# Conditioned residual stack on eight cores: vectors gathered as 64 rows and spread by products, biases summed in PSUM, x turned on TensorE

**Profile.** The page is one execution under the profiler, slowest core; times in us unless marked ns, Lnnn a source line. Parts: engine busy times, 40 slices in busy tenths (PEclk is TensorE's granted clock), DMA queues, the critical chain, the costliest instruction groups (busy, mean ns, idle before and its releaser), DMA issues.

```text
span 165.9 us, 2303 instructions; the slowest of 8 cores (161.3 to 165.9 us)
## 1 busy us (share of the span) xinstructions
PE 136.2 (82%) x796; PEld 104.3 (63%) x796; DVE 119.7 (72%) x211; ACT 64.3 (39%) x129; POOL 93.8 (57%) x117
## 2 busy tenths in 40 slices
PE   0934699769999968799699999999998998998470
PEld 0832346146459757789599878689886566966210
DVE  0007919996699999976953679196875898996783
ACT  4009465546451781350844431352240512361020
POOL 6375057946774505398999975085884300670390
PEclk9995589975899999999999999999999999999965
DMA  0899988997339789050000000000000000002003
GB/s 4 261 227 349 324 264 267 288 330 302 139 26 267 280 237 380 19 190 0 4 0 0 0 4 0 0 0 4 2 0 0 0 0 0 4 0 91 35 0 126
DMA packets 7438, 18.35 MB, mean 111 GB/s; under 512 B 866, under 2 KB 1378, under 8 KB 7428
## 3 DMA queue, kind: packets, MB, share of 16 engines
q1 hardware_dynamic: 5188, 9.18, 17.5%
q0 software_dynamic: 2048, 8.93, 17.0%
q10 hardware_dynamic: 192, 0.11, 0.3%
HBM read 17.17 MB, written 1.05 MB: 110 GB/s over the span
## 4 chain that ended last, share of the span: by engine, by line
PE 35%; DVE 26%; POOL 18%; issue 11%; DMA 6%; ACT 2%; DVEq 0%; POOLq 0%
PE bank L1283 8%; PE bank L1297 6%; PE bank L1430 6%; POOL work L459 6%; DMA w_land<-in_w_rows,rows_t 6%; PE bank L1466 4%; PE bank L1276 3%; DVE vj L947 3%; PE bank L1444 3%; DVE wg_r L861 2%; POOL wtemp_r L431 2%; DVE work L1039 2%; POOL w_land L326 2%; DVE work L1078 2%; POOL ln_land L400 2%
## 5 line engine op out<-in xcount | busy, mean ns | idle before, releaser
L1283 PE MATMUL bank<-x2h,wg_r 128*128 128x256 f32 x192 | 24.6, 284 | 3.4 <-DVE bank L994 1.9
L1283 PEld LDWEIGHTS bank<-x2h,wg_r 128*128 128x128 f32 x192 | 23.4, 188 | 4.8 <-DVE bank L994 2.0
L459 POOL TENSOR_TENSOR work<-work 128x448 f32<-128x448 f32 (+6 forms) x28 | 22.8, 814 | 3.6 <-DVE work L1039 1.5
L1297 PE MATMUL bank<-w_land,work 128*128 128x512 f32 x32 | 18.4, 723 | 2.3 <-DMA w_land<-in_w_rows,rows_t 2.3
L1039 DVE TENSOR_TENSOR work<-bank,work 128x512 f32<-128x512 f32 (+7 forms) x32 | 13.2, 450 | 7.7 <-POOL work L459 4.8
L411 POOL TENSOR_TENSOR work<-work,scal 128x1 f32<-128x1 f32 x8 | 2.5, 311 | 28.5 <-DVE work L1082 17.8
L1430 PE MATMUL bank<-gh,amath 128*128 128x512 f32 x48 | 13.3, 409 | 1.0 <-DVE work L1039 1.0
L326 POOL DMA_INDIRECT w_land<-in_w_rows,rows_t x8 | 8.2, 1030 | 9.3 <-PE bank L1297 7.1
L1050 DVE TENSOR_TENSOR w_land<-bank,blend_n 128x512 f32<-128x512 f32 x16 | 10.9, 689 | 3.4 <-PE bank L1430 3.4
L1297 PEld LDWEIGHTS bank<-w_land,work 128*128 128x128 f32 x32 | 7.0, 234 | 10.0 <-issue 10.0
L1466 PE MATMUL bank<-wout_r,x2h 128*128 128x512 f32 x48 | 12.2, 400 | 0.8 <-DVE work L1104 0.8
(11 more groups left out here) (172 smaller groups left out, 295.6 us busy)
## 6 DMA issues: line engine op xcount, KB each, us to landing
work<-in_L_cond_Wg SPq DMA_DIRECT2D x2, 1024.0 KB, 12.8
work<-in_x SPq DMA_DIRECT2D x4, 256.0 KB, 8.0
work<-in_xT SPq DMA_DIRECT2D x4, 256.0 KB, 8.0
work<-in_L_cond_Wsoma SPq DMA_DIRECT2D x1, 1024.0 KB, 8.7
w_land<-in_L_cond_Wtemp SPq DMA_DIRECT2D x1, 1024.0 KB, 7.2
w_land<-in_L_cond_Wout SPq DMA_DIRECT2D x1, 1024.0 KB, 9.9
gamma_beta_t<-in_gamma_beta SPq DMA_DIRECT2D x1, 512.0 KB, 8.1
out<-work SPq DMA_DIRECT2D x2, 256.0 KB, 2.1
```

The source lines that it names most:

```text
L459: g_.tensor_tensor(dst, dst, src, ALU.add).then_inc(S["acc_ready"], 1)
L1283: ins = mm(dst, weight[:, w_part, first_block + a, o * P:(o + 1) * P], act[:, x_part, a], start=(not onto and a + w_part + x_part == 0), s ...
L1297: ins = mm(ROWS[b % 2][:, :], xT[:, b % 2, a], w0_land[:, b % 2, a * C:(a + 1) * C], start=(a == 0), stop=(a == CC - 1))
```

**Timings so far.**

| what | value |
|---|---|
| time, median of 3 runs | 168.5 us (167.98 to 175.58) |
| profiled execution: span of its slowest core, core 7 | 165.9 us (cores 161.3 to 165.9) |
| TensorE matmul / weight load busy | 136.2 us / 104.3 us |
| VectorE / GpSimd / ScalarE busy | 119.7 us / 93.8 us / 64.3 us |
| HBM read / written | 17.17 MB / 1.05 MB |
| chain that ended last | TensorE 35%, VectorE 26%, GpSimd 18%, issue 11%, DMA 6% |

**Reference program.**

```python
def _L0_cond_ref(x, subject_id, weight, bias):          # 8 subjects
    return jnp.einsum('bnh,boh->bno', x, weight[subject_id]) + bias[subject_id][:, None, :]

def _L1_cond_ref(x, ids, W1, b1, W2, b2, gamma, beta):  # 10 languages, hidden width 128
    h = jax.nn.relu(jnp.einsum('bsh,bha->bsa', x, W1[ids]) + b1[ids][:, None, :])
    y = x + jnp.einsum('bsa,bah->bsh', h, W2[ids]) + b2[ids][:, None, :]
    return layernorm(y) * gamma[ids][:, None, :] + beta[ids][:, None, :]

x = x + _L0_cond_ref(x, itok_B_0_7, L0_weight, L0_bias)
x = x + _L1_cond_ref(x, itok_B_0_8, W1, b1, W2, b2, gamma, beta)
x = x + _L2_cond_ref(x, ...)   # gates, gelu, four decaying traces, Wout, layernorm * gamma + beta
x = x + _L3_cond_ref(x, ...)   # Laplacian and logistic term
```

**Patch.** The turned x is no longer loaded: TensorE turns x (`x_turn`) and ScalarE copies it. The bias leaves the gathered weight table. All vectors of a core (four for each item, two for the last layernorm) are gathered once, as 32 rows in two copies on 64 partitions; the second copy is replaced by its rounding remainder, so that one product with a chosen column of an identity pattern spreads a vector over all rows (`spread_ln`) or adds it into the sum in PSUM (`add_row`). The ids are loaded as one row and spread by a product with ones. The last two items get their own homes for gamma and beta. The order of work changes on every engine and in the loads.

```diff
 (loads, SyncE)
-            load_row_ids()
             load_ids()
-            load_x(0)
             load_x(1)
-            load_xT(0)
+            load_x(2)
+            load_x(0)
+            load_matrix(WG_X)
             load_matrix(WG_CTX)     # now waits for w0_loaded_0_0
-            load_xT(1)
-            load_xT(2)
-            load_wn1()
             load_x(3)
-            load_x(2)
-            load_xT(3)
-            load_matrix(WG_X)
-            load_matrix(SOMA)
             load_matrix(TEMP)
-            load_gamma_beta()
+            load_wn1()
+            load_matrix(SOMA)
             load_matrix(OUT)
 (GpSimd)
-            def table_rows():
-                pool.wait_ge(S["ids_loaded"], 16)
-                g_.tensor_scalar(rows_t[:, :, :], ids_t[:, :, :], P, None, ALU.mult).then_inc(S["rows_made"], 1)
-...
+            def gather_vectors():
+                pool.wait_ge(S["vec_rows_made"], 1)
+                g_.indirect_dma_start(vec_raw[:, :], None, vec_rows,
+                                      bass.IndirectOffsetOnAxis(ap=vec_row[:, :], axis=0)).then_inc(S["vec_loaded"], 16)
-            def x_plus_b0(b):
-                pool.wait_ge(S[f"w0_loaded_{b % 2}_1"], 16 * (b // 2 + 1))
-                pool.wait_ge(S[f"x_loaded_{b}"], 16)
-                g_.tensor_tensor(xs[:, b], xs[:, b], w0_land[:, b % 2, CC * C:(CC + 1) * C], ALU.add).then_inc(S["xb0_ready"], 1)
-            def x1_plus_b2(b):
-                wait_ln(b, 0)
-                pool.wait_ge(S["x1_ready"], b + 1)
-                g_.tensor_tensor(ln_part(b, 0), ln_part(b, 0), xs[:, b], ALU.add).then_inc(S["xb2_ready"], 1)
             def x1_plus_beta(b):
-                wait_ln(b, 2)
+                pool.wait_ge(S["ln_made"], 2 * b + 2)
                 pool.wait_ge(S["x1_ready"], b + 1)
...
+            make_pick()
+            make_identity()
             make_row_numbers()
-            make_ln_pick()
-            gather_ln_rows()
-            make_identity()
-            table_rows()
             make_iotas()
             gather_w0(0, 0)
+            gather_vectors()
             gather_w0(0, 1)
+            gather_w1(0)
             gather_w0(1, 0)
-            gather_w1(0)
             gather_w0(1, 1)
-            gather_w1(1)
             gather_w0(2, 0)
-            x_plus_b0(0)
+            x1_plus_beta(0)
             gather_w0(2, 1)
...
 (ScalarE)
+            def copy_ln(n):
+                act.wait_ge(S["ln_spread"], n + 1)
+                if n in LN_AFTER_L0:
+                    act.wait_ge(S["l0_done"], 2 * LN_AFTER_L0[n] + 2)
+                if n == 4:
+                    act.wait_ge(S["x2_ready"], 1)
+                a_.activation(spread_home(n), ln_bank(n)[:, :], ACT.Copy).then_inc(S["ln_made"], 1)
+            def x_turned(b):
+                act.wait_ge(S["x_turned"], b + 1)
+                a_.activation(xT[:, b], TURNS[b % 2][:, :].rearrange("p (a t) -> p a t", a=CC), ACT.Copy).then_inc(S["xT_ready"], 1)
 (VectorE)
+            def table_rows():
+                ...
+                dve.wait_ge(S["ids_loaded"], 16)
+                v_.tensor_copy(ids_f[:, :], ids_row[:, :]).then_inc(S["ids_cast"], 1)
+                dve.wait_ge(S["row_no_f_made"], 1)
+                dve.wait_ge(S["ids_spread"], 1)
+                v_.scalar_tensor_tensor(rows_t[:, :], ids_ps, float(P), row_no_f[:, :].to_broadcast([P, 2 * NB]),
+                                        ALU.mult, ALU.add).then_inc(S["rows_made"], 1)
+                ...
             def x1_row(b):
                 dve.wait_ge(S["l0_done"], 2 * (b + 1))
-                dve.wait_ge(S["xb0_ready"], b + 1)
                 v_.tensor_tensor(xs[:, b], ROWS[b % 2][:, :], xs[:, b], ALU.add).then_inc(S["x1_ready"], 1)
             def y_row(b):
...
-                dve.wait_ge(S["xb2_ready"], b + 1)
-                v_.tensor_tensor(xs[:, b], ROWS[b % 2][:, :], ln_part(b, 0), ALU.add).then_inc(S["y_ready"], 1)
+                v_.tensor_tensor(xs[:, b], ROWS[b % 2][:, :], xs[:, b], ALU.add).then_inc(S["y_ready"], 1)
 (TensorE)
+            def add_row(dst, q):
+                return mm(dst, pick_r[:, q:q + 1].to_broadcast([2 * LO, P]), vec_r[:, :], start=False, stop=True)
+            def ids_broadcast():
+                pe.wait_ge(S["ones_made"], 1)
+                pe.wait_ge(S["ids_cast"], 1)
+                mm(ids_ps, ones_row[:, :], ids_f[:, :], start=True, stop=True).then_inc(S["ids_spread"], 1)
+            def x_turn(b):
+                pe.wait_ge(S[f"x_loaded_{b}"], 16)
+                ...
+                turn(TURNS[b % 2], xs[:, b]).then_inc(S["x_turned"], 1)
             def l0(b, half):
...
+                if half:
+                    if b == 0:
+                        pe.wait_ge(S["pick_made"], 1)
+                        pe.wait_ge(S["vec_lo"], 1)
+                    ins = add_row(ROWS[b % 2][:, :], VECS * b)
                 ins.then_inc(S["l0_done"], 1)
             def adapter(b):
                 pe.wait_ge(S["h_ready"], b + 1)
-                mm(ROWS[b % 2][:, :], hT, w1_land[:, b % 2, CC * H1 + 1:NW1], start=True, stop=True).then_inc(S["l1_done"], 1)
+                mm(ROWS[b % 2][:, :], hT, W1_AT[b][:, CC * H1 + 1:NW1], start=True, stop=False)
+                add_row(ROWS[b % 2][:, :], VECS * b + 1).then_inc(S["l1_done"], 1)
-            def spread_ln(b, part):
...
+            def spread_ln(n):
+                ...
+                mm(ln_bank(n)[:, :], pick_r[:, spread_row(n):spread_row(n) + 1].to_broadcast([2 * LO, P]), vec_r[:, :],
+                   start=True, stop=True).then_inc(S["ln_spread"], 1)
+            ids_broadcast()
+            x_turn(0)
+            blend_turn()
+            x_turn(1)
+            warm_up(2)
+            x_turn(2)
+            warm_up(1)
             warm_up(0)
-            warm_up(1)
-            blend_turn()
-            warm_up(2)
-            spread_ln(0, 0)
-            spread_ln(0, 1)
             l0(0, 0)
+            spread_ln(0)
             l0(0, 1)
...
```

More of the change, by code:

```diff
@@ L34, in cond_resid_kernel @@
     HALF = CC // 2 * C
-    assert w0_rows_0.shape[1] == HALF and w0_rows_1.shape[1] == HALF + C and w1_rows.shape[1] == NW1 and ln_rows.shape[1] == 3 * C
+    VECS = 4
+    N_PICK = VECS * NB + 2
+    LO = 32
+    assert w0_rows_0.shape[1] == HALF and w0_rows_1.shape[1] == HALF and w1_rows.shape[1] == NW1 and vec_rows.shape[1] == C
+    assert row_ids.shape[0] == 2 * LO and N_PICK <= LO
     with ExitStack() as ctx:
@@ L142, in cond_resid_kernel, with ln_part, spread_row, spread_home @@
         R1 = work[:, plan["prod"][0]:plan["prod"][0] + CC * C].rearrange("p (a c) -> p a c", a=CC)
[L144 to L148, removed]
+        def ln_part(b, part):
+            if b % 2 == 0:
+                return buf("soma1")[:, part * C:(part + 1) * C]
+            n = b - 1 + part
+            return buf("xT")[:, n * C:(n + 1) * C]
+        W0_AT = 2 * [w0_land[:, 0], w0_land[:, 1]]
+        W1_AT = 2 * [w1_land[:, 0], w1_land[:, 1]]
+        N_SPREAD = 2 * NB + 2
+        LAST_SPREAD = 2 * NB
+        LN_AFTER_L0 = {2: 0, 3: 1, 6: 2, 7: 3}
+        def spread_row(n):
+            return VECS * (n // 2) + 2 + n % 2 if n < LAST_SPREAD else VECS * NB + n - LAST_SPREAD
+        def spread_home(n):
+            return ln_part(n // 2, n % 2) if n < LAST_SPREAD else gamma_beta_t[:, (n - LAST_SPREAD) * C:(n - LAST_SPREAD + 1) * C]
         R2, R3 = (w0_land[:, n, 0:CC * C].rearrange("p (a c) -> p a c", a=CC) for n in range(2))
@@ L208, in cond_resid_kernel, with ln_bank @@
         hT_ps = B_A1[:, 0:T]
+        ids_ps = B_A1[:, 0:2 * NB]
+        TURNS = bank[6:8]
+        def ln_bank(n):
+            return (HALVES if n < 6 else RING)[n % 2]
         ident_ready = sem("ident_ready")
@@ L238, in load_ids @@
             def load_ids():
[L239 to L248, removed]
+                sp.dma_start(ids_row[:, :], ids.rearrange("(o n) -> o n", o=1)).then_inc(S["ids_loaded"], 16)
             def load_x(b):
@@ L318, in gather_w0 @@
             def gather_w0(b, half):
-                pool.wait_ge(S["rows_made"], 2)
                 if b >= 2:
                     pool.wait_ge(S["l0_done"], 2 * (b - 2) + half + 1)
[L323 to L327, removed]
+                else:
+                    pool.wait_ge(S["rows_made"], 1)
@@ L357, in make_identity, with make_pick @@
                                  pattern=[[-1, P]], channel_multiplier=1).then_inc(ident_ready, 1)
[L359 to L365, removed]
+            def make_pick():
+                g_.memset(pick_raw[:, :], 0.0).then_inc(S["pick_step"], 1)
+                for n, off in enumerate((0, -LO)):
+                    pool.wait_ge(S["pick_step"], n + 1)
+                    g_.affine_select(out=pick_raw[:, :], in_=pick_raw[:, :], compare_op=ALU.not_equal, fill=1.0, base=off,
+                                     pattern=[[-1, N_PICK]], channel_multiplier=1).then_inc(S["pick_step"], 1)
             def make_iotas():
@@ L586, in relu @@
```

(172 more changed lines are left out.)

399 lines of the change are left out of this document (173 added, 226 removed).

**Forecast.** The prediction took the kernel as bound by TensorE once under way and by its loads before that. Its terms, -4.4 - 4.5 - 1.0 + 3.7 = -6.2 us, gave 162.3 us, with 157.5 to 167.0 as the range.

**After the run.**

| | before | after |
|---|---|---|
| time, median of 4 runs each, us | 168.24 (165.86 to 175.58) | 159.76 (158.93 to 161.95) |
| profiled execution: slowest core, us | 165.9 (core 7) | 157.4 (core 0) |
| all cores, us | 161.3 to 165.9 | 154.8 to 157.4 |
| HBM read, MB | 17.17 | 13.09 |

A forecast was written before the change was run, and what follows sets the result against it.

The forecast's parts named there:

- The opening is bound by loads: From 10 to 40 us: TensorE idles 5.0 and 2.6 us in two 10 us stretches, DMA engines 98% busy, clock 0.59 and 0.78.
- The first product comes 4.4 us earlier: Opening, first product of TensorE: it starts at 13.5 us in place of 17.9, counted as -4.4 us.
- The gaps behind and the low clock: TensorE's idle gaps of 2.6 us (30 to 40 us) and 3.3 us (60 to 70), and low clock: 4.5 us back.
- TensorE pays 7.1 us more: Added turns (4.5 us) and vector products (7.8 less 5.2 us) on TensorE: 7.1 us more, of which 3.7 count.
- The new order wins 1 us at the end: End of the kernel: the new order of work may win 1 us.
- The rival: Opening: first gather lands as late as before, no gap closes, 3.7 us and ScalarE's copies count: about 172 us; slower, chance 0.07.

**Why the forecast of 162.3 us was near, and which of its steps failed.**

The main cause of the 8.5 us is the new order of work from about 54 us on, and the forecast had it at 1 us. With that order put back alone on the four computing engines, the kernel took 164.8 us in place of 159.8: 5.0 us (4.0 on the median core), and the ratio to the kernel before went from 0.955 [0.949, 0.961] to 0.983 [0.974, 0.992]. In the new order VectorE starts the fourth item's second layernorm ahead of chunk terms that wait for TensorE, at 61.5 us in place of 69.9; its x2 comes at 68.1 us in place of 74.4, and TensorE's stop of 2.3 us for it, with half clock behind it on most cores, is gone. That accounts for the 3.1 us won ahead of the first state product; what wins the 1.4 us behind it was not traced. From the first gate product to the end the kernel with the old late order takes as long as the kernel before, less 2.2 us of work that the changed one does earlier. The late order was split only once: with GpSimd alone left in the new order the kernel took 168.3 us.

The remaining 3.5 us belong to the opening: a first product 1.4 us earlier on the median core, and 2.2 us more work of TensorE in the same time before the first gate product, with 0.6 us of idle time in place of 2.7 and a granted clock of 1.00 in place of 0.81. No single run isolates them as a sum. What the runs show is how thin they are: 1 MB of unused bias columns in the gathers cost 4.1 us (about 1 on the median core), and the bias columns together with GpSimd's additions 7.4 us (167.2 us). Those 7.4 us are more than the opening won and no share of the 8.5: the new load order has the fourth x behind the gate matrix, TensorE waits 5.4 to 6.8 us for it with the wider gathers, and the stretch from the first layer-0 product to the first gate product takes 39.5 us, where the changed kernel takes 31.5 and the kernel before 31.4. Behind the first gate product that kernel is as fast as the changed one, so the late order wins its part with either bias path.

- *The opening is bound by loads, and TensorE's idle time and low clock there can be got back.* Right. TensorE was busy 8.8 of the 10 us from 10 to 20 (5.0 before) and all of those from 30 to 40 (7.4 before), with a granted clock of 1.00 (0.59 and 0.78 before).
- *The first product comes 4.4 us earlier, and the end with it.* The step failed as a term of the sum. The slowest core did have it at 13.8 us in place of 17.9, but 17.9 was the latest of eight cores (14.4 to 17.9) and 13.8 the earliest (13.8 to 15.7): on the median core it came at 14.7 in place of 16.1, 1.4 us. Nor does the end follow it: with the ids loaded by broadcast again the slowest core had its first product at 16.2 us, and the kernel took 159.6 us, no more than the changed one. On the median core its first product was 1.1 us later and its end 0.6 us.
- *The gaps behind and the low clock give 4.5 us.* Mis-sized. On the slowest cores both gaps that it counted (2.6 us from 30 to 40 us, 3.3 from 60 to 70) closed, the time without matmuls fell by 9.6 us (29.7 to 20.1) over the whole span, and products that both kernels have became cheaper: the 32 of layer 0 went from 18.4 to 15.5 us, and these with the hidden layer, the adapter and the warm-ups from 33.0 to 27.7.
- *TensorE pays 7.1 us more, 3.7 of which count.* The price was right: turns 3.5 us (4.5 forecast), vector products 3.1 (2.6), the ids' product 0.6 (left out), 7.2 in all. What counts was over-sized, for the old products gave those 5.3 us back, at a clock that is full in the opening now, and TensorE's busy time rose by 1.1 us only. Putting the turned x back as a load, without the turns, cost 1.5 us.
- *The new order wins 1 us at the end.* The largest miss, under-sized by 4 us: it wins 3.1 us between the first gate product and the first state product, and 1.4 behind. The forecast laid the idle time from 60 to 70 us to VectorE and to late layernorm rows. The trace of the kernel before shows no wait for such rows there: VectorE is busy 9.8 of those 10 us, and TensorE has three waits in this part, 1.9, 1.6 and 1.5 us, all for VectorE. With the new opening and the old late order two of them are gone and the third is 2.3 us, followed by a granted clock of 0.78 on the slowest core.
- *The rival: the first gather lands as late as before, about 172 us.* It did not happen in the changed kernel, whose slowest core had its first half gather before 13.8 us, against 17.8 before. Its kind of loss appears where the new data path is put into the old orders: 174.6 us, with TensorE waiting 4.9 us for a gather and the clock at 0.69 from 10 to 20 us; most of the loss, 6.4 us, lies between the first gate product and the first state product, in waits for VectorE.

So -4.4, -4.5, -1.0 and +3.7 came near the outcome by luck: a first term that was too large and an order term that was too small made up for each other; the sum was not read off the right places. That the terms add at all was the hidden assumption: the new data path in the old order loses 6 us against the kernel before (174.6 against 168.2), and with the old bias path the opening loses what the late order wins (167.2, ratio 0.999).

**What to carry to other kernels.**

Read an opening on the median core as well as on the slowest one, and count an earlier start at the end only where no wait behind it would take it up. Where an engine that bounds the kernel waits for a second engine, look in that engine's queue for work that nobody needs yet and that stands ahead; here the late order as a whole was worth 5 of 8.5 us. A stall of TensorE can be priced twice, once for the wait (2.7 us in one case here) and once for the half clock of the products behind it (2.6 us), and on eight cores the unluckiest one sets the time. A load put behind a large one in its queue wants checking against everything that other queues move at the same time.

**What the runs showed of the hardware.**

- A stall of 4.7 us for a load (the fourth x on one core, with the wider gathers) was followed by four products of 3.62 us, against 1.88 on a core that waited 0.9 us; the first gate product came 5.3 us later, 2.7 from the load and nearly all of the rest from the clock, which was granted at 0.70 from 30 to 40 us. The Trainium skill, "TensorE: Matmul & The Clock Gate", section "What's actually happening", has the same two levels, a default of 1.2 GHz and 2.4 GHz that activity releases; the trace agrees. Shorter stops were not all alike: one of 2.4 us was followed by a clock of 0.50 (14 to 16 us) in the kernel that loads the turned x; with the old late order one of 2.34 us was followed by four turns at 1.11 us together on one core, and on another, after the same wait, by four at 0.66 us and a clock of 1.00.
- A load of 256 KB that was issued at 13.6 to 13.8 us behind a megabyte in the same queue, beside gathers in another that had been widened by a megabyte, landed at 27.8 us on one core and at 30.5 on another of the same execution; with the narrower gathers it landed at 26.0 to 26.6. Which core is late changes from execution to execution, and a kernel that leaves no room for it is as slow as its latest core: 161.9 us where six of eight cores took 157.1 or less.
